# Turning the order of w1's pairs in every second panel of w2, and sharing the last layer norm's scaling between three engines

**Trace summary.** One profiled execution on the slowest core, in us unless ns is written; L12 is line 12 of the kernel. 1 busy time (PEld: TensorE's weight loads), 2 busy tenths in 40 slices (PEclk: granted clock), 3 DMA queues, 4 the chain that ended last, 5 costly groups with the idle time before them and its releaser, 6 DMA issues.

```text
span 5521.0 us, 66053 instructions; the slowest of 8 cores (5505.0 to 5521.0 us)
## 1 busy us (share of the span) xinstructions
PE 5163.1 (94%) x23440; PEld 2304.6 (42%) x23440; DVE 3364.9 (61%) x3971; ACT 440.9 (8%) x646; POOL 504.9 (9%) x952
## 2 busy tenths in 40 slices
PE   6997998997998997899999999999999999998992
PEld 2443443443443443344444444444444444443441
DVE  4555555555555777855555555555555765767887
ACT  0000000000000222011111111111111000000000
POOL 1001001001001000000000000000000000010000
PEclk8998998998998998999999999999999999999996
DMA  9999989989989455656666655665555888888875
GB/s 168 156 152 161 154 157 163 162 148 160 164 153 164 168 179 162 152 118 123 125 120 121 122 113 118 122 126 108 99 100 96 202 189 206 188 186 210 189 163 221
DMA packets 298928, 840.15 MB, mean 152 GB/s; under 512 B 22640, under 2 KB 120432, under 8 KB 288880
## 3 DMA queue, kind: packets, MB, share of 16 engines
q0 software_dynamic: 142656, 480.31, 52.5%
q1 hardware_dynamic: 138528, 284.31, 19.4%
q10 hardware_dynamic: 17424, 71.31, 3.3%
HBM read 1128.91 MB, written 153.62 MB: 232 GB/s over the span
## 4 chain that ended last, share of the span: by engine, by line
PE 87%; DMA 6%; DVE 3%; issue 2%; another core or an unknown queue 1%; POOL 0%; ACT 0%; DVEq 0%; SPq 0%; ACTq 0%; POOLq 0%
PE ps L470 87%; DMA mcw<-w2l 4%; DMA hsw<-hs_d 1%; DMA mcw<-xfm 1%; DVE mcw L617 1%; DVE ob L952 1%; DMA x<-xfm 1%; DVE mcw L823 0%; DVE hsw L630 0%; DVE r1b L819 0%; DVE pt L954 0%; POOL mcw L239 0%; DVE pt L952 0%; PE ps L390 0%
## 5 line engine op out<-in xcount | busy, mean ns | idle before, releaser
L470 PE MATMUL ps<-mcw,comb 128*128 128x512 bf16 x13120 | 2913.7, 381 | 55.4 <-DMA mcw<-w2l 43.3
L470 PEld LDWEIGHTS ps<-mcw,comb 128*128 128x128 bf16 x13120 | 1287.5, 98 | 1630.5 <-issue 100.8
L598 DVE TENSOR_TENSOR comb<-raw,raw 128x2048 bf16<-128x2048 bf16 (+2 forms) x1060 | 1261.2, 1193 | 602.3 <-PE ps L470 390.8
L470 PE MATMUL ps<-mcw,raw 128*128 128x512 bf16 x5248 | 1207.0, 383 | 59.1 <-DVE mcw L617 58.9
L470 PEld LDWEIGHTS ps<-mcw,raw 128*128 128x128 bf16 x5248 | 513.7, 98 | 696.6 <-issue 89.2
L470 PE MATMUL ps<-hsw,comb 128*128 128x512 bf16 x3440 | 766.1, 381 | 10.1 <-DMA hsw<-hs_d 9.4
L470 PEld LDWEIGHTS ps<-hsw,comb 128*128 128x128 bf16 x3440 | 338.1, 98 | 423.5 <-issue 23.8
L929 DVE SCALAR_TENSOR_TENSOR pt<-ps,dsa,pt 128x512 f32<-128x512 f32 x480 | 346.2, 746 | 259.7 <-PE ps L470 257.7
L470 PE MATMUL ps<-hsw,raw 128*128 128x512 bf16 x1376 | 321.2, 384 | 26.4 <-DVE hsw L630 26.4
L498 ACT COPY t<-ps 128x512 f32<-128x512 f32 x165 | 96.7, 586 | 2331.3 <-PE ps L470 2152.9
L232 POOL DMA_DIRECT2D raw<-w1l x252 | 133.6, 536 | 1473.4 <-PE ps L470 1097.0
(11 more groups left out here) (93 smaller groups left out, 1960.1 us busy)
## 6 DMA issues: line engine op xcount, KB each, us to landing
raw<-w1l POOLq DMA_DIRECT2D x252, 512.0 KB, 11.6
raw<-gwl POOLq DMA_DIRECT2D x172, 512.0 KB, 7.1
raw<-uwl POOLq DMA_DIRECT2D x172, 512.0 KB, 6.1
maskb<-maskl SPq DMA_DIRECT2D x64, 1024.0 KB, 11.3
raw<-dwl POOLq DMA_DIRECT2D x128, 448.0 KB, 9.0
pt<-part_d SPq DMA_DIRECT2D x48, 1024.0 KB, 9.3
part_d<-pt ACTq DMA_DIRECT2D x45, 1024.0 KB, 11.6
mcw<-w2l POOLq DMA_DIRECT2D x64, 512.0 KB, 38.7
```

The costliest lines, as they stand in the source:

```text
L470: mm = t.matmul(ps[n % 8], left[i][:, k * 128:(k + 1) * 128], right[:, k, :], start=(k == 0), stop=(k == nk - 1))
L598: v.tensor_tensor(comb[i][:, 0:n], raw[b0][u % 2][:, 0:n], raw[b1][u % 2][:, 0:n], op).then_inc(S[f"wc{i}"], 1)
```

**Timings so far.**

| | before |
|---|---|
| time, median of 3 | 5511.78 us (5510.54 to 6071.99) |
| profiled execution | 5522.5 us, span 5521.0 us on its slowest core (5505.0 to 5521.0) |
| TensorE matmul busy | 5163.1 us (94%) |
| VectorE busy | 3364.9 us (61%) |
| ScalarE busy | 440.9 us (8%) |
| chain of waits | TensorE 87%, DMA 6%, VectorE 3% |
| chain, loads of `mcw` from w2 | 4% of the span |
| chain, VectorE multiply in the last norm (L952) | 1% |
| ScalarE copies from PSUM, 128x512 (L498, L500) | 586 ns each |
| loads of `raw` from w1 | 252 of 512.0 KB, median 11.6 us from issue to landing |

**Reference program.**

```python
# x: [2, 4096, 4096] f32; w1, w2: [4096, 4096] f32
attn = einsum('ds,td->st', w1, w2) * sparse_mask
y = gelu(einsum('bds,st->bdt', x, attn) + b2)
x = layernorm(x + y)
gate = x @ (gate_w * gate_s).T          # gate_w, up_w: [11008, 4096] int32
up   = x @ (up_w * up_s).T
out  = (silu(gate) * up) @ (down_w * down_s).T
x = layernorm(x + out)                  # the last norm
```

**Patch.** In the odd panels the 16 pairs of w1 are taken backwards. The first unit of panels 1, 2 and 3 (units 16, 32 and 48) then has the same pair as the unit ahead of it, so its four raw loads and its five left sums are not done; `ld(u)` counts the loaded units, and buffers and semaphore counts go by it. The four loads of the next unit are now all issued ahead of the panel's right operands. The order of masks and of the stores of attn follows.

In the last norm the first 6 of the 16 pairs of blocks (12 of 32 blocks) are no longer done by VectorE. TensorE multiplies each 128 x 128 f32 piece by an identity matrix, which turns it to [tokens, features] in PSUM, four pieces to a tile of 128 x 512, 24 tiles; ScalarE scales and shifts each tile with the token's factors as per-partition scalars, and stores it. VectorE does the other 20 blocks; their stores are issued by SyncE. The identity is built through a small DRAM tensor at the start of the down projection.

```diff
+        def sp_of(u):
+            tp, n = divmod(u, HC)
+            return HC - 1 - n if tp % 2 else n
+        def same(u):
+            return 0 < u < U1 and u % HC == 0
+        def ld(u):
+            return u - min(u // HC, NTP - 1)
...
 raw_load:
-                src, n = w1l[u % HC, m, k], HC * 128
+                src, n = w1l[sp_of(u), m, k], HC * 128
...
-            g.dma_start(out=raw[b][u % 2][:, 0:n], in_=src).then_inc(S[f"ra{b}{u % 2}"], 16)
+            q = ld(u) % 2
+            g.dma_start(out=raw[b][q][:, 0:n], in_=src).then_inc(S[f"ra{b}{q}"], 16)
...
 pool_program:
+                if same(u):
+                    continue
+                last = u - 3 if same(u - 1) else u - 2
...
-                g.wait_ge(S["wc6"], wc_at(u - 2))
+                g.wait_ge(S["wc6"], wc_at(last))
                 raw_load(g, u, "21")
-                g.wait_ge(S["wc7"], wc_at(u - 2))
+                g.wait_ge(S["wc7"], wc_at(last))
                 raw_load(g, u, "12")
+                if same(u - 1):
+                    for b, i in (("11", 3), ("22", 4)):
+                        g.wait_ge(S["pd"], pd_at(last, i))
+                        raw_load(g, u, b)
                 if p:
                     for i in (2, 5):
...
-                raw_load(g, u, "22")
-                if p:
-                    raw_load(g, u, "11")
+                if not same(u - 1):
+                    raw_load(g, u, "22")
+                    if p:
+                        raw_load(g, u, "11")
...
 left_sum:
+            if same(u):
+                return
...
 sp_program, at its end:
+            for n in range(DC - 2 * NTURN):
+                r, m = divmod(n + 2 * NTURN, 2)
+                s.wait_ge(S["osub"], n + 1)
+                s.dma_start(out=out_t[:, r - NTURN + m * (HC - NTURN), :], in_=ob[r][:, m, :]
+                            ).then_inc(S["ost"], 16)
...
 pe_program, at its end:
             pe_norm(t)
+            t.wait_ge(S["eye"], 48)
+            for k in range(NTILE):
+                g, tb = divmod(k, TOK // 128)
+                w = slice(tb * 128, (tb + 1) * 128)
+                if k == 4:
+                    t.wait_ge(S["lnv"], 2 * LNV)
+                    for b in range(TOK // 128):
+                        bw = slice(b * 128, (b + 1) * 128)
+                        t.matmul(ps[0][:, b:b + 1], bcs[:, bw], ident[:, 0:1], start=True, stop=True)
+                        mm = t.matmul(ps[0][:, 8 + b:9 + b], bcms[:, bw], ident[:, 0:1],
+                                      start=True, stop=True)
+                    mm.then_inc(S["tsum"], 1)
+                if k >= 4:
+                    t.wait_ge(S["tn"], k - 3)
+                for q in range(4):
+                    r, m = 2 * g + q // 2, q % 2
+                    if tb == 0:
+                        t.wait_ge(S[f"ob{r}"], 16)
+                    mm = t.matmul(ps[4 + k % 4][:, q * 128:(q + 1) * 128], ob[r][:, m, w], ident,
+                                  start=True, stop=True)
+                mm.then_inc(S["turn"], 1)
...
 act_program, at its end:
+            a.wait_ge(S["tsum"], 1)
+            a.copy(tst[:, 0:8], ps[0][:, 0:8]).then_inc(S["tst"], 1)
+            a.mul(tst[:, 8:16], ps[0][:, 8:16], -1.0).then_inc(S["tst"], 1)
+            a.wait_ge(S["tst"], 2)
+            for k in range(NTILE):
+                g, tb = divmod(k, TOK // 128)
+                a.wait_ge(S["turn"], k + 1)
+                a.activation(ot[k], ps[4 + k % 4], AF.Identity, bias=tst[:, 8 + tb:9 + tb],
+                             scale=tst[:, tb:tb + 1]).then_inc(S["tn"], 1)
+                a.wait_ge(S["tn"], k + 1)
+                a.dma_start(out=outtm[g, tb], in_=ot[k]).then_inc(S["tout"], 16)
...
 dve_program, at its end:
             dve_norm(v, 1)
-            for n in range(DC):
-                r, m = divmod(n, 2)
+            for n in range(DC - 2 * NTURN):
+                r, m = divmod(n + 2 * NTURN, 2)
```

More of the change, by code:

```diff
@@ L66, in build_nc @@
     b2d = nc.dram_tensor("b2d", [128, DC], F32, kind="ExternalInput").ap()
-    outfm = nc.dram_tensor("outfm", [D, TOK], F32, kind="ExternalOutput").ap()
+    NTURN = 6
+    outfm = nc.dram_tensor("outfm", [D - 256 * NTURN, TOK], F32, kind="ExternalOutput").ap()
+    outtm = nc.dram_tensor("outtm", [NTURN // 2, TOK // 128, 128, 512], F32,
+                           kind="ExternalOutput").ap()
+    eye_d = nc.dram_tensor("eye_d", [128 * 129], F32, kind="Internal").ap()
     attn_l = nc.dram_tensor("attn_l", [HC, 2, 2, 128, HC * 128], BF16, kind="Internal").ap()
@@ L134, in build_nc @@
               for r in range(HC - NLAST)] + [pt[(NV - HC + r) % NPT] for r in range(HC - NLAST, HC)]
+        NTILE = NTURN // 2 * (TOK // 128)
+        ot = [at(f"ot{k}", RAW + k * 2048, (512,), F32) for k in range(NTILE)]
+        ident = at("ident", STG + 32768, (128,), F32)
+        tst = at("tst", STG + 33280, (16,), F32)
         gsa = at("gsa", CST, (FC,), F32)
@@ L157, in build_nc @@
         names += ["pt0", "pt1", "pt2", "pst0", "pst1", "pst2", "sq", "acc"]
-        names += [f"ob{r}" for r in range(HC - NPT)] + ["ost", "omul", "osub"]
+        names += [f"ob{r}" for r in range(HC - NPT)] + ["ost", "omul", "osub",
+                                                       "eye", "turn", "tsum", "tst", "tn", "tout"]
         S = {n: stack.enter_context(nc.semaphore(n)) for n in names}
@@ L176, in td_at @@
             return 2 * u if u <= U2 else 2 * (u - 1)
+        def sp_of(u):
[5 more added lines that the diff above has]
+            return u - min(u // HC, NTP - 1)
         def ra_at(u):
-            return 16 * ((u + 1) // 2)
+            return 16 * ((ld(u) + 1) // 2)
         def wc_at(u):
-            return u + NG if u < U2 else u + NG - 1
+            return ld(u) + NG if u < U2 else ld(u) + NG - 1
         EV3 = {1: 2, 3: 4, 6: 5, 4: 7, 7: 8}
@@ L304, in sp_program @@
             for u in range(U1):
-                tp, sp = divmod(u, HC)
+                tp, sp = u // HC, sp_of(u) // 2 * 2
                 s.wait_ge(S["mx"], 4 * (u + 1))
                 if u + 2 < U1:
-                    s.dma_start(out=maskb[u % 2], in_=maskl[(u + 2) // HC, (u + 2) % HC]
+                    s.dma_start(out=maskb[u % 2], in_=maskl[(u + 2) // HC, sp_of(u + 2)]
                                 ).then_inc(S[f"mk{u % 2}"], 16)
@@ L313, in sp_program @@
                     for k in range(2):
-                        dst = attn_l[tq:tq + 8, tp // 2, k, :, (sp - 1) * 128:(sp + 1) * 128]
+                        dst = attn_l[tq:tq + 8, tp // 2, k, :, sp * 128:(sp + 2) * 128]
                         s.dma_start(out=dst.rearrange("q p w -> p q w"),
@@ L385, in sp_program @@
                 s.dma_start(out=ob[r], in_=part_t[:, r::HC, :]).then_inc(S[f"ob{r}"], 16)
+            for n in range(DC - 2 * NTURN):
[3 more added lines that the diff above has]
+                            ).then_inc(S["ost"], 16)
+            s.wait_ge(S["ost"], 16 * (DC - 2 * NTURN))
         def pe_norm(t):
@@ L402, in pe_program @@
                     t.wait_ge(S["lnv"], LNV)
-                left = {i: raw["22" if i == 4 else "11"][u % 2] if i in (3, 4) else comb[i]
+                q2 = ld(u) % 2
+                left = {i: raw["22" if i == 4 else "11"][q2] if i in (3, 4) else comb[i]
                         for i in PROD}
@@ L412, in pe_program @@
                                 if c == 0:
-                                    t.wait_ge(S[f"ra{b}{u % 2}"], ra_at(u))
+                                    t.wait_ge(S[f"ra{b}{q2}"], ra_at(u))
                                 for n in range(2):
@@ L419, in pe_program @@
                                     mm = t.matmul(ps[(7 * u + q) % 8],
-                                                  raw[b][u % 2][:, c * 128:(c + 1) * 128],
+                                                  raw[b][q2][:, c * 128:(c + 1) * 128],
                                                   right[:, c, :], start=(c == 0 and k == 0),
@@ L451, in pe_program @@
                     if i in (3, 4):
-                        t.wait_ge(S[f"ra{'11' if i == 3 else '22'}{u % 2}"], ra_at(u))
+                        t.wait_ge(S[f"ra{'11' if i == 3 else '22'}{q2}"], ra_at(u))
                     else:
@@ L541, in act_program @@
             h_load(a, 0)
+            eye = eye_d[0:128 * 128].rearrange("(a b) -> a b", b=128)
+            a.wait_ge(S["zero"], 3)
+            a.wait_ge(S["ones"], 1)
+            a.dma_start(out=eye, in_=accs[:, 0:128]).then_inc(S["eye"], 16)
+            a.wait_ge(S["eye"], 16)
+            a.dma_start(out=eye_d.rearrange("(a b) -> a b", b=129)[:, 0:1], in_=ones[:, 0:1],
+                        allow_slow_non_contiguous=True).then_inc(S["eye"], 16)
+            a.wait_ge(S["eye"], 32)
+            a.dma_start(out=ident, in_=eye).then_inc(S["eye"], 16)
             for v in range(NV):
@@ L553, in act_program @@
             act_norm(a, 1)
-            for n in range(DC):
-                r, m = divmod(n, 2)
```

(25 more changed lines are left out.)

**Effect.** Change in run time: -0.89%.

| | before | after |
|---|---|---|
| time, median | 5511.16 us (4 runs, 5505.34 to 6071.99) | 5462.08 us (4 runs, 5456.82 to 6401.01) |
| ratio, 95% interval | | 0.9911 [0.9889, 0.9934] |
| span of the profiled execution, slowest core | 5521.0 us | 5455.0 us |
| TensorE matmul busy | 5163.1 us | 5187.9 us |
| VectorE busy | 3364.9 us | 3322.9 us |

The kernel is 49 us faster, 0.9%.

What follows compares the result with a forecast made beforehand. Loads of right operands were taken to bound panel starts, and VectorE the last norm's end. From 5511.8 us, 21 us for the panels and 28 us for the norm came off: 5463 us, range 5448 to 5490.

Steps and rivals of the forecast that it cites:

- The panels, 21 us forecast: At three panels' starts, 1.05 MB less queued ahead lands the right operands about 7 us earlier each, 21 us in all.
- the prediction's rate: At a panel's start the DMA engines are full, at 139 GB/s.
- All four are ahead: At a panel's start all four next-unit blocks precede the right operands, two before; so only 1.05 MB leaves the queue ahead.
- The dropped left sums give nothing: At panel starts, the dropped left sums ran under matmuls, so dropping them gains nothing.
- The last norm, 28 us forecast: In the last norm VectorE does 20 blocks, not 32, of 2.46 us: 30 us less, taken as 28.
- What TensorE and ScalarE need a tile: Last norm: TensorE at most 2.3 us a tile, 46 us for 20; ScalarE's 586 ns copies are not the limit.
- The stores fit narrowly: In the last norm stores must go at 340 GB/s, where they went at 216 with DMA share 0.54.
- The clock: Last norm: if the clock stays at 0.50, 20 tiles take some 90 us, ending 11 us later; 5523 us without panel gains.

**Why the prediction was right.**

The prediction was 5463 us; the kernel takes 5462 us, where it took 5511, a ratio of 0.9911 [0.9889, 0.9934]. That it is met to 1 us is luck, as runs of one kernel vary by some 10 us; that both parts have the forecast size is not. Two causes make the gain: 12 of the last norm's 32 blocks leave VectorE, which sets the end there (82.0 us before, 53.3 after, 29 us), and 1.05 MB of loads no longer stand in the DMA queue when a panel's right operands are released (some 7 us at each of three panels; 17 to 23 us in all).

**The panels, 21 us forecast.** The step was: at a panel's start the path goes through the loads of the right operands; 1.05 MB of raw loads leave the queue ahead of them; at 139 GB/s that is 7 us at each of three panels. With the turned order alone the kernel took 5488.5 us in the median against 5511.2 before, 23 us less; the slowest core of a die, which more runs show, took 17 us less (5486.8 against 5503.7). The main cause of this part is now known more exactly than the prediction put it. It is the 1.05 MB that GpSimd used to issue 6 and 1.5 us ahead of the first right operand (426.8 and 431.7 us, the operand at 433.2) and now issues one unit, 24 us, earlier, in the buffer that the dropped loads leave free, so that they are through before TensorE lets go of the old operands. The last raw block ahead of the operands used to land 12.6 us behind their first issue, and now lands 0.2 us behind it. With the same loads in the same order, but two of them (1.05 MB) issued at the moment of release, the kernel took 5512.7 us and all was lost; with four (2.1 MB) the slowest core of a die took 5529.0 us, 25 us more than before the change. From no block issued at that moment to two and to four, the way through the three panels grew, by the traces, by 22 and then 25 us, 7 to 8 us a panel for 1.05 MB (5 and 9 by the slowest cores of dies); the prediction's rate gives 7.5. The loads dropped were not the gain in themselves: a kernel that drops them and issues the next ones late has none of it.

**"All four are ahead" of the right operands** was true of the order and would have misled if taken as a cost. When two of them were moved behind the right operands, a further 7 us a panel were expected and nothing came beyond what runs vary (5492.4 us where 5488.5 were taken without it; by the slowest cores of dies 2 us less): they had been issued 14 and 7 us ahead of the operands and the later one landed 1.2 us behind the operands' first issue, so little of them was left in the queue. Two more blocks behind the operands, four in all, held up nothing that shows.

The Trainium skill, DMA: Bandwidth & Descriptors, section "Two DMAs through the same engine are not ordered", says that within one queue of one DMA engine descriptors start in order but are pipelined. The traces agree: 1.05 MB issued in the same queue right ahead of the operands delayed them by 7 to 8 us, and 1.05 MB more issued behind them did not.

**The dropped left sums give nothing**: right. With the 15 sums dropped and all loads kept the ratio to before was 1.0001 [0.9983, 1.0020].

**The last norm, 28 us forecast.** The step was: 12 of 32 blocks of 2.46 us leave VectorE, 30 us, less a little for a narrow fit of the stores. From the first multiply to the end it took 82.0 us before and 53.3 us after; with the shared norm alone the kernel took 5480.3 us in the median, 31 us less than before, and the slowest core of a die 26 us less. VectorE still sets the end, with 20 blocks of 2.47 us and no wait between them.

**What TensorE and ScalarE need a tile** was mis-sized without effect. TensorE was put at up to 2.3 us a tile, with weight loads and matmuls one after the other; it took 1.13 us, since the weight loads (0.97 us a tile) run beside the matmuls. ScalarE was said not to be the limit; of the tiles it is. An activation of 0.78 us, then the wait for its own end and the issue of the store, make 1.30 us, and TensorE waits for it:

```profile
5423.70 0.97 PEld L536 LDWEIGHTS ps<-ident,ob 128*128 128x128 f32 x8 [0.33 <-issue]
5423.73 1.13 PE L536 MATMUL ps<-ident,ob 128*128 128x128 f32 x8 [0.17 <-ACT ot L634]
5424.10 0.78 ACT L634 ACTIVATE ot<-ps,tst 128x512 f32<-128x512 f32 x1 [0.52 <-ACT ot L634]
5424.96 0.34 ACTq L637 DMA_DIRECT2D outtm<-ot  x1
```

These are rows of the last norm after the change. The 24 tiles were through 10 us before VectorE, so neither size mattered.

**The stores fit narrowly**: right. The prediction asked for 340 GB/s; 355 were moved from 5420 to 5440 us, with a DMA share of 1.04, where before 216 were moved at 0.54. There is no room left in this stretch; that with fewer blocks on VectorE the DMA engines would be next is argued from this and was not tried.

**The clock** was the way in which it could have gone wrong: with TensorE's tiles at half clock throughout, the norm would end 11 us later than before. The granted clock was 0.50 (1.2 GHz) from 5401.7 to 5410 us, when TensorE, after 8 us without work, turned the tokens' factors; it was 0.73 in the next 10 us, and 0.98 from 5420 to 5440 us, with TensorE busy in 14.2 of these 20 us. So the low level did not last, and VectorE, which sets the end, took 1.22 to 1.23 us for an operation of 128 x 1024 in all three stretches.

**What to carry to other kernels.**

Here a load that waited for a buffer was held up by what was in its queue at the moment of release, not by all that stood ahead of it in the program: look at the issue times, and ask of every other load in that stretch whether a free buffer would let it go earlier, or whether it can go behind. The longest piece of the chain of waits can stay as long as it was while the stretch gets shorter; measure from the first issue to the return of full pace. When the end of a kernel is one engine's row of equal blocks, the gain by sharing them is the blocks taken times one block's time, as long as the others and the DMA engines are through first.

**What was not expected of the hardware.**

At a panel's start, where most of the bytes are loads of f32 that land as bf16 (11.2 of the 14.6 MB moved from 425 to 515 us before the change), the DMA engines are full (share 1.03) at 139 GB/s, and plain f32 stores fill them (1.04) at 355 GB/s. Part of that is that a byte landed as bf16 is two bytes read: 12 raw loads fewer, 6.3 MB as landed, took 12.5 MB off the bytes read from HBM.

A 128 x 128 f32 piece through TensorE by an identity took 0.28 us at full clock (1.13 us for four). A single column against 128 x 128 f32 weights isn't free either: 16 such matmuls, recorded in 32 parts, filled 6.95 of 8.3 us at half clock, 0.43 us each, with a weight load of 0.55 us recorded beside every one. They put the tokens' factors onto partitions, and ScalarE's tiles could not begin before them.
